# A reordered passage into the second feed-forward block, and its last down projection among the third block's first products

## The edit

In the passage: tile 1's transposes come later on all engines, statistics on VectorE are moved, VectorE's split makes `hi2` before `lo1`, and the down projection of tile 0 gets bank 1 instead of 7. The sync engine's queue issues one load, one store and one residual load ahead of the last wait for GpSimd. At the end of the block, the last tile's down projection, its evacuation, its transposes and the last two residuals are placed in the third block's first part; the projection uses bank 6.

```diff
# attention_plan: banks
-                    for t in range(2):
-                        tail(turn(), f"N{t}", "dve_fn", "lo", t)
+                    tail(turn(), "N0", "dve_fn", "lo", 0)
...
                 transposed((turn(), turn()), e)
+                if last:
+                    tail(turn(), "N1", "dve_fn", "lo", 1)
...
-                    tail(7, "W0", "act_fy", "y", 0)
+                    tail(1, "W0", "act_fy", "y", 0)
...
-        for job, made in zip(ffn3["jobs"], (f_read[1], f_read[0], ("act_fy", "y"), f_read[2], f_read[3], ("act_fy", "y"))):
-            ffn3["prior"][job] = (*made, LAST)
+        for job, made in zip(ffn3["jobs"], ((*f_read[1], LAST), (*f_read[0], LAST), ("act_fy", "y", LAST - 2),
+                                            (*f_read[2], LAST), (*f_read[3], LAST), ("act_fy", "y", LAST - 1))):
+            ffn3["prior"][job] = made
...
+        def f_out_ps(t):
+            return ps[attn["banks"].bank["W0"] if t == 0 else 6 if t == LAST else (5, 2)[t % 2]][:, :]
# sync engine, loop over the attention's tiles
                 sp.dma_start(view(y_d)[i], ay[:, :, :]).then_inc(out_y, 16)
+                if i + 1 == NT:
+                    f_load(6)
+                    f_store(0)
+                    f_residual(2)
                 wait(sp, "pool_ys", "ys", i)
...
-            for k in range(2, NT):
+            for k in range(3, NT):
# tensor engine
                 for u, U in enumerate(PAIR):
-                    first(u, U, off, terms)
                     if f["n"] and u == 0:
-                        f_back(LAST)
+                        first(u, U, off, terms, range(KT - 1))
+                        f_last(LAST)
+                        first(u, U, off, terms, range(KT - 1, KT))
+                    else:
+                        first(u, U, off, terms)
+                    if f["n"]:
+                        f_back(LAST - 1 + u)
...
-                b = ps[(5, 2)[t % 2]]
-                if t >= 2:
+                b = f_out_ps(t)
+                if t == LAST:
+                    wait(pe, "act_nB", "hi", NI)
+                elif t >= 2:
...
                 tern_norm(1, "B", NI)
-                f_last(LAST)
-                f_back(LAST - 1)
...
                 f_norm(0)
-                f_norm(1)
                 output_projection(hh - 1)
                 transposed_keys(o)
                 back(hh - 1)
                 transposed_outputs(e)
+                f_norm(1)
                 state_products(o)
# scalar engine
                     silu(u, U, off)
+                    if f["n"] and u == 0:
+                        f_evacuate(LAST)
...
-            def f_split(t, names=("lo1", "hi2", "lo3")):
+            def f_split(t, names=("hi2", "lo1", "lo3")):
# vector engine
+                    if nf and u == 0:
+                        for m in (0, 2):
+                            wait(dve, "pool_f1", f"lo{m}", LAST)
                     gated(u, U, off)
-                    if nf and u == 0:
-                        f_residual(LAST)
+                    if nf:
+                        f_residual(LAST - 1 + u)
...
                 f_normalise(3)
-                f_stats(4)
                 f_split(1)
                 residual(NHALF - 1)
+                f_stats(4)
...
-                f_residual(LAST - 1)
...
# vector engine, last piece of attention
-                    if last:
-                        for t in range(2):
-                            f_normalise(t)
                     for h in range(2):
                         phi(f"K{o}.{h}")
+                    if last:
+                        f_normalise(0)
                     for j in range(2):
                         divided(e, j)
...
-                        for t in range(2):
-                            f_norm_low(t)
+                        f_normalise(1)
+                        f_norm_low(0)
                     if hh:
                         residual(hh - 1)
+                    if last:
+                        f_stats(2)
...
                     accumulated(o)
+                    if last:
+                        f_norm_low(1)
                     masked(o)
...
                     if last:
-                        f_stats(2)
-                        f_split(0, ("lo1",))
-                        divided(o, 0)
                         f_normalise(2)
-                        divided(o, 1)
-                        f_split(0, ("hi2", "lo3"))
+                        for j in range(2):
+                            divided(o, j)
+                        f_split(0)
+                        f_stats(3)
                         f_norm_low(2)
                         for j in range(2):
                             low_outputs(o, j)
-                        f_stats(3)
                         continue
...
-                    else:
-                        for t in range(2):
-                            f_stats(t)
                     for j in range(2):
                         low_outputs(o, j)
                     accumulated(o + 1)
                     masked(o + 1)
+                    if hh + 2 == NHALF:
+                        for t in range(2):
+                            f_stats(t)
# gpsimd
                 f_low(1, 0)
+                f_low(1, 2)
                 f_rstd(4)
-                f_low(1, 2)
```

More of the change, by code:

```diff
@@ L302, in build_kernel @@
                             ("act_fn", ["hi", "full"]), ("act_f1", ["full0", "hi0", "hi1", "full1", "full2", "hi3", "full3"]),
-                            ("act_fy", ["y"]), ("dve_fs", STATS), ("dve_fx", ["xn"]), ("dve_f1", ["lo1", "hi2", "lo3"]),
+                            ("act_fy", ["y"]), ("dve_fs", STATS), ("dve_fx", ["xn"]), ("dve_f1", ["hi2", "lo1", "lo3"]),
                             ("dve_fr", ["res"]), ("pool_fr", ["rs"]), ("dve_fn", ["lo"]), ("pool_f1", ["lo0", "lo2"])):
@@ L683, in product, with first @@
                     ins.then_inc(*T[f"pe_{name}{U}"].step("y" if name == "W3" else f"{x}{m}"))
-                def first(u, U, n, terms):
+                def first(u, U, n, terms, ms=range(KT)):
                     hi_in, lo_in = (a[u][:, :].rearrange("p (k n) -> p k n", k=1) for a in (nh, nl))
                     wait(pe, f"pool_n{U}", "lo", n)
-                    for m in range(KT):
+                    for m in ms:
                         for x, w in (("g", W1), ("v", W2)):
@@ L752, in f_first @@
                         wait(pe, *f_read[m], t - 1)
+                        if t == 2 and m == 0:
+                            wait(pe, "act_fy", "y", 0)
                         b = ps[f_bank[m]]
@@ L767, in f_last @@
                 else:
-                    b = bank("W0")
+                    bank("W0")
                 parts = []
@@ L1191, in f_evacuate @@
                 wait(act, "pe_fy", "T", t - 2)
-                nc.scalar.activation(yf[t % 2][:, :], ps[(5, 2)[t % 2] if t else X["banks"].bank["W0"]][:, :], ACT.Identity).then_inc(*T["act_fy"].step("y"))
+                nc.scalar.activation(yf[t % 2][:, :], f_out_ps(t), ACT.Identity).then_inc(*T["act_fy"].step("y"))
             def ffn_act():
@@ L1202, in ffn_act @@
                 tern_norm(1, "B", NI)
-                f_evacuate(NT - 1)
             X = attn
@@ L1283, in attention_act @@
                         exp_relu(f"K{o}.{h}")
-                    if not last:
+                    if last:
+                        table(ACT.Gelu)
+                    else:
                         norm(hh + 1)
@@ L1288, in attention_act @@
                     if last:
-                        table(ACT.Gelu)
                         f_norm(0)
-                        f_norm(1)
                     if hh:
```

## The program it belongs to

```python
x = x + 0.5 * ffn(layernorm(x))              # first block, ternary weights
h = layernorm(layernorm(x), ln1)
x1 = layernorm(x) + linear_attention(h)      # 16 heads of 64, causal within 256 tokens
x = x + x1 + gelu(layernorm(x1, ln2) @ Wf1) @ Wf2    # second feed-forward block, hidden width 512
x = x + 0.5 * ffn(layernorm(x))              # third block, same weights as the first
# ffn(h): silu(h W1 s1) * (h W2 s2) -> gelu(. H1 s) -> gelu(. H2 s) -> . W3 s
```

## Where the time went without the edit

| | before |
|---|---|
| median time, 3 runs | 855.03 us |
| the profiled execution's own time | 854.77 us |
| span in the profile | 853.0 us |
| TensorE (PE) busy | 793.9 us, 93% |
| ScalarE (ACT) busy | 571.3 us, 67% |
| VectorE (DVE) busy | 565.1 us, 66% |
| GpSimd (POOL) busy | 353.3 us, 41% |

### Profiler output for the unedited kernel

How to read it: one execution, slowest core, us unless ns; L and a number is a source line. 1 busy time by engine, 2 the same in 40 slices (tenths; PEclk the granted TensorE clock), 3 DMA queues, 4 the chain that set the end, 5 groups by cost and what they waited for, 6 DMA issues and landing times.

```text
span 853.0 us, 27763 instructions
## 1 busy us (share of the span) xinstructions
PE 793.9 (93%) x11682; PEld 670.9 (79%) x11682; DVE 565.1 (66%) x1313; ACT 571.3 (67%) x1024; POOL 353.3 (41%) x284
## 2 busy tenths in 40 slices
PE   1799999999999999999999999999778999999997
PEld 0688878877788888888888889888666778888886
DVE  8665565465878788787778778779768782818120
ACT  3687777757655666665666565666737777777774
POOL 4597979682101001010100101000144497979784
PEclk9999999999999999999999999999989999999999
DMA  7002120201001001010100102001004410201010
GB/s 259 0 26 56 44 60 15 69 19 51 15 3 38 12 0 50 0 50 0 37 13 0 50 0 71 15 12 47 18 25 136 111 50 13 62 13 51 1 50 27
DMA packets 56700, 33.53 MB, mean 39 GB/s; under 512 B 1984, under 2 KB 55232, under 8 KB 56640
## 3 DMA queue, kind: packets, MB, share of 16 engines
q1 hardware_dynamic: 56640, 32.79, 13.4%
HBM read 22.29 MB, written 10.49 MB: 38 GB/s over the span
## 4 chain that ended last, share of the span: by engine, by line
PE 67%; ACT 14%; DVE 9%; issue 4%; POOL 4%; DMA 1%; SPq 0%; ACTq 0%; DVEq 0%; POOLq 0%
PE ps L681 33%; PE ps L848 15%; PE ps L652 6%; PE ps L911 4%; PE ps L922 4%; ACT rr L1219 3%; ACT ee L1218 3%; PE ps L938 2%; DVE ol L1642 2%; PE ps L894 2%; ACT vt L1240 2%; ACT kf L1248 2%; POOL alA L1759 1%; PE ps L744 1%; POOL alB L1759 1%
## 5 line engine op out<-in xcount | busy, mean ns | idle before, releaser
L1218 ACT ACTIVATE ee<-ps 128x512 f32<-128x512 f32 x128 | 78.0, 610 | 98.0 <-PE ps L848 62.7
L1859 POOL TENSOR_TENSOR as<-as,power 128x4 f32<-128x4 f32 x16 | 19.0, 1188 | 285.9 <-DVE as L1565 255.2
L1759 POOL TENSOR_TENSOR alA<-full,ahA 128x512 fp32r<-128x512 f32 x74 | 100.5, 1371 | 39.4 <-DVE ahA L1393 33.3
L1385 DVE SCALAR_TENSOR_TENSOR full<-ps,sc,gate 128x512 f32<-128x512 f32 x64 | 46.6, 748 | 103.3 <-PE ps L681 64.5
L681 PE MATMUL ps<-ahA,wh 128*128 128x512 f32 x288 | 113.5, 394 | 1.2 <-POOL alA L1759 1.2
L681 PE MATMUL ps<-ahB,wh 128*128 128x512 f32 x288 | 113.4, 394 | 0.6 <-POOL alB L1759 0.6
L681 PE MATMUL ps<-alA,wh 128*128 128x512 f32 x288 | 112.2, 390 | 0.0
L681 PE MATMUL ps<-alB,wh 128*128 128x512 f32 x288 | 112.2, 390 | 0.0
L1759 POOL TENSOR_TENSOR alB<-full,ahB 128x512 fp32r<-128x512 f32 x76 | 99.3, 1319 | 13.1 <-ACT ahB L1120 7.4
L1119 ACT ACTIVATE full<-ps,sc 128x512 f32<-128x512 f32 x86 | 59.5, 692 | 33.1 <-PE ps L681 22.8
L1219 ACT ACTIVATE rr<-ps 128x512 f32<-128x512 f32 x128 | 78.3, 612 | 0.0
(11 more groups left out here) (181 smaller groups left out, 2186.5 us busy)
## 6 DMA issues: line engine op xcount, KB each, us to landing
wst<-in_ternary SPq DMA_DIRECT2D x5, 512.0 KB, 7.9
stage<-in_attn SPq DMA_DIRECT2D x4, 512.0 KB, 4.8
xlnA<-x_scratch SPq DMA_DIRECT2D x8, 256.0 KB, 2.9
axr<-x_scratch SPq DMA_DIRECT2D x8, 256.0 KB, 3.1
yx_scratch<-ay SPq DMA_DIRECT2D x8, 256.0 KB, 2.3
xs_scratch<-axs SPq DMA_DIRECT2D x8, 256.0 KB, 2.4
xlnA<-yx_scratch SPq DMA_DIRECT2D x8, 256.0 KB, 2.9
xlnB<-yx_scratch SPq DMA_DIRECT2D x8, 256.0 KB, 3.0
```

The lines of the kernel that those rows point to most:

```text
L1218: nc.scalar.activation(ee[k][:, :], src[:, :], ACT.Exp).then_inc(*X["act"].step(f"e_{name}"))
L1385: nc.vector.scalar_tensor_tensor(fulll[m][:, :], ps[f["bank"]["L1", U, m, "v", n]][:, :], sc[:, KT + m:KT + m + 1], gate[k % NS][:, :], AL ...
L1759: return nc.gpsimd.tensor_tensor(dst, src, hi.bitcast(F32), ALU.subtract)
```

## Timing with the edit

The kernel now needs 1.5% less time.

| | before | after |
|---|---|---|
| median time | 855.14 us, 4 runs (853.61 to 856.96) | 841.91 us, 4 runs (841.11 to 842.91) |
| ratio, 95% interval | | 0.9845 (0.9822 to 0.9868) |
| the profiled execution's own time | 854.77 us | 841.11 us |
| span in its profile | 853.0 us | 839.3 us |
| TensorE busy | 793.9 us, 93% | 790.7 us, 94% |

What follows compares the result with a forecast made beforehand. TensorE, busy for 93% of the span, was taken to bound the kernel. The terms 11.0 - 2 + 3 + 2.5 = 14.5 us, all on TensorE's path, gave 841 us, range 836 to 848.

Steps and rivals of the forecast that it cites:

- main cause: Passage from attention into the feed-forward block: TensorE's 9.37 us stop before the first down projection, waiting for its PSUM bank, goes.
- the load's term: Load ending the chain for 3.12 us, queued behind a store waiting for GpSimd; issuing it earlier saves about 3 us.
- The clock: First down projection's 12 products after the stop: 4.65 us against 3.01 later, granted clock 0.66; 1.6 us gained.
- What was given back: At the passage: about 2 us lost, an estimate, as VectorE's statistics and root, hidden by the gap, stand in the open.
- The reordering ahead of the gap: Remaining reordering before the 9.37 us stop: counted as nothing.
- The end of the block: Last down projection placed among the third block's first products: saves at most 3.8 us, counted as 2.5.
- The way to end slower that the forecast named: Passage: statistics behind masking hold transposes some 3 us, 9.4 us stop moves to next first products; about 859 us, slower 0.03.

## Afterwards

### Why the prediction was right, and where its terms were off

The forecast was 841 us with 836 to 848; 841.91 us was measured. The forecast gain of 14.5 us was 13.2, and its main cause was the one named. The closeness of the sum is in part luck: the load's term was about 2 us too large and a new stop of 1.0 us was not in it, and against these stood 0.7 us more at the end of the block and 1.1 us in the steady tiles that was not in it either.

"Lead" below is how much earlier TensorE starts a piece of its work in the trace after than in the trace before.

**The main cause.** Before the change TensorE stood still for 9.37 us ahead of tile 0's down projection, although that product's operands were there (the last of them, GpSimd's, at 613.5 us). It wrote PSUM bank 7, which held a hidden row of tile 1, and the reader of this row, VectorE's split of tile 1, stood in VectorE's order behind a normalisation and statistics. After the change the product starts at once, at 614.69 instead of 623.35 us, and TensorE's lead at tile 2's first products is 10.41 us of the 14.25 us that it has when the third block runs.

**It took both parts.** The forecast said that the projection waits only for its bank, and that the change also puts the split earlier. With the new bank alone in the kernel before, the time was 848.69 against 855.94 us, about half of the gain: the stop of 9.37 us was gone, but two of 1.53 and 1.43 us stood ahead of later pieces of work, which wait for VectorE's late normalisation and for the same late split, and the clock still fell. The whole change with the old bank took 848.70 us: VectorE's order without the bank cuts the stop to 3.98 us. Only with both does TensorE run on.

**The clock.** The forecast added 1.6 us because the projection's 12 products took 4.65 us behind the stop and 3.01 us elsewhere, at a granted clock of 0.66 over that stretch. It held: 1.75 us of the lead come in this one piece of work (8.66 to 10.41). Two expectations for the experiments left the clock out and came out too small. With the old bank put back 846 us was expected and 848.70 measured, with the old order of the sync engine's queue put back 843 and 845.76; the clock makes up 1.7 and 1.5 us of these 2.7 and 2.8 us.

**What was given back.** The forecast took back about 2 us for work that the gap had hidden. VectorE's statistics and GpSimd's root of tile 4 now stand in the open: the low part of tile 3, which must be read before its bank takes the transposes of tile 4, stands behind them in VectorE's order, TensorE waits 1.34 us ahead of these transposes, and 1.5 us of the lead go (10.41 to 8.89). That was sized well. The reordering ahead of the gap was counted as nothing. As a sum that held up to tile 0's first products (lead 0.39 to 0.49), but in its parts it did not. Stops of 0.95, 0.30, 0.20 and 0.92 us of the kernel before are gone. Against that, TensorE stops for 2.30 us ahead of tile 0's transposes (the lead falls to -0.61). In VectorE's order ahead of them now stand the first two tiles' statistics, put behind the attention's masking (590.72 to 593.51 us), and also the two `kt` instructions, which the change puts ahead of the normalisation; no run separates the two:

```profile
593.51 1.29 DVE L1565 SCALAR_TENSOR_TENSOR kt<-ee,rr 128x512 f32<-128x512 f32 x2
594.72 1.13 DVE L1371 SCALAR_TENSOR_TENSOR xnA<-xlnA,bagA,rsA 128x128 f32<-128x128 f32 x4
```

Behind tile 0's first products one cost is left: the split of tile 0, now in one piece behind both of the attention's divisions, holds one of tile 1's products for 1.01 us.

**The load.** The forecast said about 3 us for a load that was queued behind GpSimd's sum. This term was too large: the lead grows by only 1.1 us there (8.89 to 9.98). Yet with the load and the two transfers beside it put back behind the wait for that sum the kernel took 845.76 us, 3.9 us more, of which the trace shows 1.8 us as a longer stop and 1.5 us as a clock at half behind it. A length in the chain of waits (3.12 us) is not the idle time that it causes: in the trace before, TensorE itself stopped for 1.80 us at this place and kept its clock. The term fits the undoing, by a mechanism that the forecast did not have (the clock), and is too large for the way from before to after.

**The end of the block.** The forecast counted 2.5 us for placing the last down projection among the third block's first products. From the third block's transposes of tile B to its first hidden product the lead grows by 3.2 us (11.07 to 14.25), but two parts of the change work on it. Before the change this stretch took 14.90 us, after it 11.72. With the placing undone it takes 13.30 us; with VectorE's split in its old order it takes 11.94 us. So either alone removes the wait for GpSimd in good part, and together they gain little more: 1.6 us is what the placing adds to the rest, about 3 us what it would be worth alone. The whole times of these two kernels, 843.71 and 842.66 us, do not tell them from the 841.91 of the change.

**What the forecast missed.** The order of the split inside the loop (`hi2` first) was no term of the sum. It moves GpSimd's subtraction out of VectorE's normalising, which falls from 2.85 to 1.1 to 1.2 us for the last four tiles; VectorE no longer sets the pace there, and a tile takes TensorE 6.4 instead of 6.9 us. With the old order back this cost 1.7 us in the trace. It fell into the sum unseen, and balanced part of what the load gave less than forecast. At the start of the loop the overlap is still there: tile 4's normalising takes 2.17 us, and tile 5's 3.27 us beside two of GpSimd's subtractions and its sum, on the chain that ended last:

```profile
630.56 3.27 DVE L1371 SCALAR_TENSOR_TENSOR xnB<-xlnB,bagB,rsB 128x128 f32<-128x128 f32 x4
```

Sum by the lead: +9.9 us from tile 0's first products to tile 2's (0.49 to 10.41: the stop and its clock, less the 1.01 us), -1.5 in the open statistics, +1.1 at the load, +1.1 in the steady tiles, +3.2 at the end, 13.8 in all beside the 14.5 forecast.

**The way to end slower that the forecast named** (the first two statistics hold the transposes for some 3 us, and VectorE's order moves the 9.4 us stop to the next first products) was real in both halves, but small: 2.30 us for the first half; the second half is what the bank alone showed, two stops of 3.0 us together, ahead of transposes and not of first products, and with VectorE's order changed too it did not occur.

### What to carry to other kernels

When an engine stops for something that its next instruction doesn't read, look for the buffer that the instruction writes: a PSUM bank given out one turn too early ties the product to another engine's place in its own order. Change both, the bank and the order of the engine that empties it, since the next piece of work often needs the same late result. Price a wait by the idle time that the bounding engine itself shows, not by the length of the link in the chain, and add the products behind it if they run at half the clock.

### What the runs showed of the hardware

- **A stop of about 2 us can halve TensorE's clock, or not.** Behind the same stop of 2.30 us in the same place the granted clock stayed at 1.00 (2.4 GHz) in the kernel after, and fell to 0.50 (1.2 GHz) in the kernel with the old end of the block: from the transposes of tile 0 to the transposes back TensorE took 4.24 us (595.91 to 600.15) and 5.79 us (597.23 to 603.02). In the traces of three other kernels here (old bank, old queue, old split) a stop of 2.29 to 2.31 us at this place was followed by 1.00. A stop of 2.14 us was followed by 0.50, one of 1.80 us in the kernel before by 1.00. Each fall cost more than its stop: 1.5 us in two places, 1.7 to 1.8 behind the down projection's stop, 2.4 with the new bank alone, where tile 2's first products took 5.27 us (623.90 to 629.17) and take 2.84 after the change (621.11 to 623.95). In the four runs of the kernel after, the time goes with the mean clock (841.11 and 841.47 us at 0.999, 842.36 at 0.997, 842.91 at 0.996); in those of the new bank alone it does not (845.83 us at 0.996, 849.57 at 0.997).
- **VectorE's normalising takes longer beside GpSimd's subtraction.** One normalising instruction of tile A has a median of 344 ns and a longest of 1393 ns between 600 and 690 us in the trace before; four of them took 2.85 us beside two of GpSimd's subtractions of 1.3 us, and 1.13 to 1.19 us when hardly any of such a subtraction fell into them. With the split's order alone put back, the 2.85 us came back. The Trainium skill's page "SBUF — State Buffer" (section "Who interferes with whom") says that a VectorE instruction with two inputs in SBUF contends with a GpSimd instruction that reads SBUF, because its second input comes through a read interface that the two share, and calls the sharing an exclusive lock. The trace agrees in kind: single instructions of 1.39 us stand among others of 0.34. Whether the normalising counts as an instruction with two such inputs, its second operand being one factor per row, no run here shows by itself.
